# Gate product in four column strips, and token groups ahead of the experts' weights, in a fused attention and mixture-of-experts kernel

**Trace summary.** One profiled execution on the slowest core, in us unless ns is written; L12 is line 12 of the kernel. 1 busy time (PEld: TensorE's weight loads), 2 busy tenths in 40 slices (PEclk: granted clock), 3 DMA queues, 4 the chain that ended last, 5 costly groups with the idle time before them and its releaser, 6 DMA issues. The chain is left out here.

```text
span 1318.8 us, 31499 instructions
## 1 busy us (share of the span) xinstructions
PE 1197.9 (91%) x8222; PEld 843.9 (64%) x8223; DVE 1038.3 (79%) x2816; ACT 698.9 (53%) x1453; POOL 595.0 (45%) x774
## 2 busy tenths in 40 slices
PE   3689999999999999999999697999999999999995
PEld 2377777777777777777777564555545555555553
DVE  4578888888888888888888437998977777777774
ACT  1767767677676776767677444333223333333332
POOL 2255555555555554554555100677413444334433
PEclk9899999999999999999999798999999999999997
DMA  6578686776867768677686643444843333333332
GB/s 174 163 242 288 237 290 233 258 268 244 291 223 278 253 246 292 235 277 248 246 288 234 225 127 104 129 116 137 202 81 54 55 55 56 56 56 55 55 55 28
DMA packets 105188, 235.88 MB, mean 179 GB/s; under 512 B 24536, under 2 KB 65248, under 8 KB 96704
## 3 DMA queue, kind: packets, MB, share of 16 engines
q1 hardware_dynamic: 89984, 211.23, 48.4%
q0 software_dynamic: 15168, 24.23, 9.4%
HBM read 124.43 MB, written 110.99 MB: 179 GB/s over the span
## 5 line engine op out<-in xcount | busy, mean ns | idle before, releaser
L411 ACT ACTIVATE S<-S,low 128x128 f32<-128x128 f32 (+3 forms) x515 | 289.5, 563 | 188.3 <-DVE low L534 176.1
L541 DVE COPY PT<-pT 128x512 f32<-128x512 f32 (+1 forms) x352 | 224.3, 637 | 70.5 <-PE pT L712 66.6
L1500 PE MATMUL ph<-W,xT 128*128 x568 | 268.9, 596 | 0.0
L534 DVE CUSTOM_DVE_ANT_0 S<-pK,R 128x128 f32<-128x128 f32 (+3 forms) x516 | 241.9, 478 | 4.6 <-issue 2.7
L704 PE MATMUL pK<-kz,qz 128*128 128x128 f32 (+3 forms) x516 | 199.1, 391 | 23.7 <-DVE low L534 23.0
L712 PE MATMUL pT<-ident,S 128*128 128x128 f32 x1280 | 203.8, 279 | 8.7 <-ACT S L411 5.5
L1056 POOL DMA_INDIRECT out_dram<-y_both,add_idx x71 | 119.1, 1678 | 201.4 <-DMA out_dram<-y_both,add_idx 185.6
L405 ACT ACTIVATE E<-pE 128x512 f32<-128x512 f32 (+1 forms) x364 | 199.1, 548 | 5.2 <-PE pE L698 3.4
L1222 DVE TENSOR_TENSOR u<-ph,B 128x512 f32<-128x512 f32 x206 | 139.7, 687 | 58.7 <-PE ph L1500 49.4
L712 PEld LDWEIGHTS pT<-ident,S 128*128 128x128 f32 x1280 | 146.6, 141 | 37.5 <-issue 21.4
L357 POOL TENSOR_SCALAR_AFFINE_SELECT R<-R 128x512 f32<-128x512 f32 x130 | 82.4, 634 | 169.5 <-DMA R<-rel 155.4
(11 more groups left out here) (174 smaller groups left out, 1884.7 us busy)
## 6 DMA issues: line engine op xcount, KB each, us to landing
rel<-E SPq DMA_DIRECT2D x33, 1024.0 KB, 4.8
R<-rel SPq DMA_DIRECT2D x33, 1024.0 KB, 5.6
rel<-E SPq DMA_DIRECT2D x33, 768.0 KB, 4.0
R<-rel SPq DMA_DIRECT2D x33, 768.0 KB, 6.6
rel<-E SPq DMA_DIRECT2D x33, 512.0 KB, 2.9
R<-rel SPq DMA_DIRECT2D x33, 512.0 KB, 4.8
scratch<-in_L_ffn_w_dram SPq DMA_DIRECT2D x40, 256.0 KB, 2.9
xrow<-slot_rows SPq DMA_DIRECT2D x71, 128.0 KB, 2.0
```

The lines of the kernel that those rows point to most:

```text
L411: nc.scalar.activation(s, s, ACT.Exp, bias=low[i][:, h:h + 1], scale=-1.0).then_inc(expd, 1)
L534: nc.vector.tensor_tensor_reduce(out=S[i][:, h, :], in0=pK[h % 2][:, 0:WIDTH[i]], in1=R[i][:, h, :], scale=-SCALE, scalar=-MASKED, op0=ALU ...
L541: nc.vector.tensor_copy(PT[n % 2][:, h:h + len(hs), 0:i + 1, :], place(n, h)[:, 0:len(hs) * (i + 1), :].rearrange("p (h j) q -> p h j q", ...
L1500: return nc.tensor.matmul(ph[k][:], rows, W13[:, e, c, at:at + F2], start=(c == 0), stop=(c == KD - 1))
```

**Old kernel.**

| | us |
|---|---|
| kernel, median of 3 runs (lowest, highest) | 1324.28 (1323.54, 1325.64) |
| profiled execution, time of its own | 1320.53 |
| its span | 1318.8 |
| PE busy in the span | 1197.9 (91%) |
| DVE busy | 1038.3 (79%) |
| ACT busy | 698.9 (53%) |
| passage: attention's last write to first tile's sums on DVE | 740 to 818 |

**Computes.**

```python
x = x + tanh(g_xattn) * attention(layernorm(x), ctx, ctx)     # 8 x 512 tokens of 256, 16 heads
xt = layernorm(x).reshape(-1, 256)
logits = xt @ gate_w.T                                        # 8 experts
scores = softmax(logits)
idx = top_k(scores + gate_b, 2)[1]                            # two experts for each token
a = swiglu((xt @ w1.T + b1) * (xt @ w3.T + b3))               # 512 columns, in pairs
routed = sum over the chosen experts of score * (a @ w2.T + b2)
shared = swiglu((xt @ sw1.T + sb1) * (xt @ sw3.T + sb3)) @ sw2.T + sb2
out = x + tanh(g_ffn) * (routed + shared)
```

**Modification.** The gate's weights (stationary) are padded to 32 columns with zeros, in the memory of a table that is filled later. Four products write four strips of 32 output rows of one bank, each for two tiles: one gate step serves eight tiles. The eviction takes 128 rows x 256 columns, and the way back is one product for four tiles (two for the eight), whose moving operand picks eight rows of each strip from the identity. The token groups start before expert 0's weights, and each expert's transposes in the loop are those of one expert earlier; the work of expert 5 now stands behind the loop. The square root of the variance moves in front of the third piece's eviction, the gate's weights are copied ahead of the root, the first expert's loads are issued ahead of the shared biases, and later the first two row loads of the routed tiles ahead of the load of slot data. The exponential stands between the evictions of expert 4's third and fourth piece.

```diff
-        by_expert = [g_lin[0:EXPERTS, :], y_both[0:EXPERTS, :]]
+        by_expert = [g, lin]
+        gateT = tok_slots[:].rearrange("p t k -> p (t k)").rearrange("p (k m) -> p k m", k=KD)
+        AHEAD = 3
@@ sync
-            sp.dma_start(B13[:, SHARED, 0:F2], row(t.sb1, F2)).then_inc(bias_in, 16)
-            ...
-            with sp.Fori(0, EXPERTS) as e:
-                (five loads)
+            weights(0)
+            sp.dma_start(B13[:, SHARED, 0:F2], row(t.sb1, F2)).then_inc(bias_in, 16)
+            ...
+            with sp.Fori(1, EXPERTS) as e:
+                weights(e)
...
+            for n in range(2):
+                sp.dma_start(xrow[n][:], slot_rows[P * n:P * n + P, 0:D]).then_inc(x_in[n], 16)
             with nc.allow_non_contiguous_dma("a slot's weights and token are nine words"):
                 sp.dma_start(slot_info[:], info).then_inc(info_in, 16)
-            for n in range(2):
-                ...
@@ scalar
-                nc.scalar.activation(by_expert[i], pG[i][0:EXPERTS, :], ACT.Copy).then_inc(gate_out, 1)
+                nc.scalar.activation(by_expert[j % 2], pG[j % 2][:, 0:2 * P], ACT.Copy).then_inc(gate_out, 1)
             for q in range(PIECES):
+                if q == 2:
+                    act.wait_ge(ln2_var, 1)
+                    nc.scalar.activation(rstd[:], var[:], ACT.Sqrt).then_inc(ln2_root, 1)
                 evict_piece(q, SHARED, q + 1)
-            act.wait_ge(ln2_var, 1)
-            nc.scalar.activation(rstd[:], var[:], ACT.Sqrt).then_inc(ln2_root, 1)
-            evict_expert(0)
-            with act.Fori(0, EARLY) as e:
+            for e in range(EARLY):
                 copy_pair(2 * e)
-                evict_expert(e + 1, range(2))
-                copy_logits(2 * e, 0)
+                evict_expert(e, range(AHEAD))
                 copy_pair(2 * e + 1)
-                evict_expert(e + 1, range(2, PIECES))
-                copy_logits(2 * e + 1, 1)
+                evict_expert(e, range(AHEAD, PIECES))
+                copy_logits(e)
+            evict_expert(EARLY, range(3))
             act.wait_ge(shifted, 1)
             nc.scalar.activation(score, expo, ACT.Exp).then_inc(exps, 1)
+            evict_expert(EARLY, range(3, PIECES))
@@ tensor
-            def gate_group(j):
+            def gate_pairs(j):
                 for i in range(2):
-                    pe.wait_ge(x4_out[i], j + 1)
+                    pe.wait_ge(x4_out[i], 2 * j + 2)
                 for k in range(KD):
-                    last = nc.tensor.matmul(pG[j % 2][0:EXPERTS, :], gateT[:, k, :], xnT[:, GROUP * j:GROUP * j + GROUP, k, :],
-                                            start=(k == 0), stop=(k == KD - 1))
+                    for r in range(HS):
+                        tile = 2 * HS * j + 2 * r
+                        last = nc.tensor.matmul(pG[j % 2][ROWS * r:ROWS * (r + 1), 0:2 * P], gateT[:, k, :], xnT[:, tile:tile + 2, k, :],
+                                                start=(k == 0), stop=(k == KD - 1))
...
             def back(j):
-                for r in range(GROUP):
-                    at = GROUP * EXPERTS * j + EXPERTS * r
-                    last = nc.tensor.matmul(pL[:, at:at + EXPERTS], by_expert[j % 2][:, r * P:(r + 1) * P],
-                                            ident[0:EXPERTS, 0:EXPERTS], start=True, stop=True)
+                pick_rows = ident[:].rearrange("p (r m) -> p r m", r=HS)[:, :, 0:EXPERTS]
+                at = 2 * HS * EXPERTS * j
+                here = pL[:, at:at + 2 * HS * EXPERTS].rearrange("p (r s e) -> p s r e", r=HS, s=2)
+                for s in range(2):
+                    last = nc.tensor.matmul(here[:, s], by_expert[j % 2][:, s * P:(s + 1) * P], pick_rows, start=True, stop=True)
...
-            expert_weights(0)
-            pe.wait_ge(gateT_out, 1)
             for e in range(EARLY):
                 turn_group(2 * e, 0)
-                expert_weights(e + 1, range(2))
-                gate_group(2 * e)
+                expert_weights(e, range(AHEAD))
                 if e:
-                    back(2 * e - 1)
+                    back(e - 1)
                 turn_group(2 * e + 1, 1)
-                back(2 * e)
-                expert_weights(e + 1, range(2, PIECES))
-                gate_group(2 * e + 1)
-            expert_weights(EARLY + 1, range(1))
-            back(2 * EARLY - 1)
-            expert_weights(EARLY + 1, range(1, PIECES))
+                expert_weights(e, range(AHEAD, PIECES))
+                if e == 0:
+                    pe.wait_ge(gateT_out, 2)
+                gate_pairs(e)
+            expert_weights(EARLY, range(1))
+            back(EARLY - 1)
+            expert_weights(EARLY, range(1, PIECES))
+            expert_weights(EARLY + 1)
             pe.wait_ge(chosen, 1)
```

More of the change, by code:

```diff
@@ L841, in ffn @@
         B2 = sb("B2", [P, SETS, D])
-        gateT = sb("gateT", [P, KD, EXPERTS])
         ones = sb("ones", [P, P])
@@ L979, in _, with weights @@
         def _(sp):
-            sp.dma_start(B13[:, SHARED, 0:F2], row(t.sb1, F2)).then_inc(bias_in, 16)
-            sp.dma_start(B13[:, SHARED, F2:], row(t.sb3, F2)).then_inc(bias_in, 16)
-            sp.dma_start(B2[:, SHARED, :], row(t.sb2, D)).then_inc(bias_in, 16)
-            with sp.Fori(0, EXPERTS) as e:
+            def weights(e):
                 for q in range(PIECES):
@@ L989, in _ @@
                     sp.dma_start(piece[q], src.rearrange("(c p) d -> p c d", p=P)).then_inc(piece_in[q], 16)
+            weights(0)
+            sp.dma_start(B13[:, SHARED, 0:F2], row(t.sb1, F2)).then_inc(bias_in, 16)
+            sp.dma_start(B13[:, SHARED, F2:], row(t.sb3, F2)).then_inc(bias_in, 16)
+            sp.dma_start(B2[:, SHARED, :], row(t.sb2, D)).then_inc(bias_in, 16)
+            with sp.Fori(1, EXPERTS) as e:
+                weights(e)
             def biases(e):
@@ L1001, in _ @@
             info = slot_rows[0:DUMP, D:ROW].rearrange("(t p) c -> p t c", p=P)
+            for n in range(2):
+                sp.dma_start(xrow[n][:], slot_rows[P * n:P * n + P, 0:D]).then_inc(x_in[n], 16)
             with nc.allow_non_contiguous_dma("a slot's weights and token are nine words"):
                 sp.dma_start(slot_info[:], info).then_inc(info_in, 16)
-            for n in range(2):
-                sp.dma_start(xrow[n][:], slot_rows[P * n:P * n + P, 0:D]).then_inc(x_in[n], 16)
             for e in range(EXPERTS - 2, EXPERTS):
@@ L1082, in copy_pair, with copy_logits @@
                                      ACT.Copy).then_inc(x4_out[1], 1)
-            def copy_logits(j, i):
+            def copy_logits(j):
                 act.wait_ge(gate_mm, j + 1)
-                nc.scalar.activation(by_expert[i], pG[i][0:EXPERTS, :], ACT.Copy).then_inc(gate_out, 1)
+                nc.scalar.activation(by_expert[j % 2], pG[j % 2][:, 0:2 * P], ACT.Copy).then_inc(gate_out, 1)
             for q in range(PIECES):
+                if q == 2:
+                    act.wait_ge(ln2_var, 1)
+                    nc.scalar.activation(rstd[:], var[:], ACT.Sqrt).then_inc(ln2_root, 1)
                 evict_piece(q, SHARED, q + 1)
-            act.wait_ge(ln2_var, 1)
-            nc.scalar.activation(rstd[:], var[:], ACT.Sqrt).then_inc(ln2_root, 1)
-            evict_expert(0)
-            with act.Fori(0, EARLY) as e:
+            for e in range(EARLY):
                 copy_pair(2 * e)
-                evict_expert(e + 1, range(2))
-                copy_logits(2 * e, 0)
+                evict_expert(e, range(AHEAD))
                 copy_pair(2 * e + 1)
-                evict_expert(e + 1, range(2, PIECES))
-                copy_logits(2 * e + 1, 1)
+                evict_expert(e, range(AHEAD, PIECES))
+                copy_logits(e)
+            evict_expert(EARLY, range(3))
             act.wait_ge(shifted, 1)
             nc.scalar.activation(score, expo, ACT.Exp).then_inc(exps, 1)
+            evict_expert(EARLY, range(3, PIECES))
             with act.Fori(EARLY + 1, EXPERTS) as e:
@@ L1174, in _ @@
             nc.vector.tensor_scalar(var[:], mean_var[:, :, 1], EPS, None, ALU.add).then_inc(ln2_var, 1)
+            nc.vector.memset(tok_slots[:], 0.0).then_inc(gateT_out, 1)
+            dve.wait_ge(gateT_out, 1)
+            dve.wait_ge(gateT_mm, 1)
+            nc.vector.tensor_copy(gateT[:, :, 0:EXPERTS], pY[:, 0:KD * EXPERTS].rearrange("p (k e) -> p k e", k=KD)).then_inc(gateT_out, 1)
             dve.wait_ge(ln2_root, 1)
@@ L1201, in _ @@
             normalize(0, 0)
-            dve.wait_ge(gateT_mm, 1)
-            nc.vector.tensor_copy(gateT[:].rearrange("p k e -> p (k e)"), pY[:, 0:KD * EXPERTS]).then_inc(gateT_out, 1)
             normalize(1, 1)
@@ L1232, in per_token @@
                 return a.broadcast_to([P, *by_token])
-            dve.wait_ge(logits, TILES // GROUP)
+            dve.wait_ge(logits, EARLY)
             dve.wait_ge(const_in, 16)
@@ L1426, in turn_pair @@
                 pe.wait_ge(xn2_done, GROUP * j + 2 * i + 2)
```

(2 more changed lines are left out.)

**Forecast.** TensorE was taken to bound the passage between attention and the feed-forward loop. Shorter periods (-18.5) and earlier start (-5.9), less 2 us each for half clock, Exp, and ACT, DVE and weights, gave -18.4: 1306 us, range 1302 to 1312.

**After the run.** Faster: a run takes 1.5% less time than it did.

| | before | changed |
|---|---|---|
| kernel, median of four runs (lowest, highest), us | 1323.91 (1323.47, 1325.64) | 1305.06 (1304.66, 1305.45) |
| profiled execution, its own time | 1320.53 | 1304.81 |
| its span | 1318.8 | 1303.1 |

The ratio is 0.9854 with a 95% interval of 0.9838 to 0.9869, or 18.85 us between the medians. The two profiled executions lie only 15.7 us apart. That of before was 3.4 us faster than the median of its kernel, so the traces are compared stage by stage and not by their spans. Each kernel has one trace, so what a trace shows of a stage holds for one execution.

The account below looks back on a forecast made before the run.

Parts of the forecast that it names:

- PE bounds the loop, so its time is what counts: Between first token transpose and first routing reduction, TensorE works 10.04 of each expert's 10.06 us, so time removed is gained.
- The strips run side by side, 0.85 us for 16 records: Gate product in 32-column strips: four products run concurrently, 16 records of 256 columns taking about 0.85 us instead of 3.44.
- the forecast gain of 2.6: Gate product of each expert: 2.6 us of TensorE time saved by moving to strips of 32 columns.
- The way back falls from about 1 us twice per expert to 0.45: Product back after the gate: two 128-row loads with short streams replace eight records per group, gaining 1.5 us per expert.
- Period 5.4 us, 18.5 us over four experts, 2 of them lost to the half clock and 2 to DVE, ACT and the loads: Expert loop: period falls from 10.06 to about 5.4 us, gaining 18.5; half clock and other engines or weights cost 2 each.
- Token groups start 5.9 us earlier: Before the loop: without expert 0 ahead and with the root two us earlier, first transposes start near 747.6, gaining 5.9 us.
- One more expert's transposes behind the logits are free: After the loop: one more expert's transposes fall into PE's idle time during routing, at no cost.
- Exp delayed by 2 us: Routing after the logits: Exp stands behind three evictions and the 1.28 us table load, losing 2 us.
- DVE's chain decides the passage's end, so the rest shifts whole: Routing chain after 795.12: unchanged on DVE, it sets the passage's end, so everything later shifts by the full gain.
- The swapped loads before the routed tiles are worth under 0.5 us: Before the routed tiles: issuing the loads in swapped order gains under 0.5 us.

**Why the prediction was right, and where its sum was not.**

Forecast were 1306 us (1302 to 1312); measured were 1305.06. The main cause is TensorE time taken out of a stretch that TensorE bounds: the period of one expert fell from 10.06 to 5.48 us, PE was busy in all of it before and after, and the new products alone, in the old order, brought the kernel from 1323.77 to 1306.54 us. The new order with the old products gave 2.5 us.

- *PE bounds the loop, so its time is what counts.* Right. With each gate product done twice (0.86 us more per expert, four times) the kernel took 1308.57 us, 3.5 more than the changed one, and in its trace the logits were ready 3.5 us later.
- *The strips run side by side, 0.85 us for 16 records.* Right: a second set of 16 took 0.87 us, against an estimated 3.4 one after the other (16 times half the 0.43 us step of a 512-column record). In the loop the first set held PE for 1.00 us and not 0.85, but the old product had held it for 3.62 per expert and not 3.44, so the forecast gain of 2.6 stood. The Trainium skill, page "TensorE: Matmul & The Clock Gate", section "Why this matters for your kernels", says that narrow outputs put at partitions 32j run concurrently, and gives a gain of 2.38 for three strips of 512 columns. The trace agrees on the concurrency, and its four strips of 256 columns reach 3.9 (3.4 over 0.87).
- *The way back falls from about 1 us twice per expert to 0.45.* Right in kind, 0.37 in size, for 0.98 twice before, and what is left of the period shrank by 0.4. With one product for each tile it held PE for 1.71 us, and the period was 6.82 instead of 5.48 us. The Trainium skill, page "TensorE: Matmul & The Clock Gate", section "LDWEIGHTS (loading the stationary operand)", has the load's time go by its columns and not by its rows, by its formula 107 ns for 128 columns. The traces agree in that rows add nothing: products with an 8-row operand stepped at 0.122 us, with a 128-row operand and 8 moving columns at 0.107. So covering four tiles with one load was the way to gain, and using more rows was free.
- *Period 5.4 us, 18.5 us over four experts, 2 of them lost to the half clock and 2 to DVE, ACT and the loads.* From the first token transpose to the first reduction of the logits the time fell from 41.63 to 25.83 us, by 15.8; forecast were 14.5. The granted clock was half from about 749.1 to 752.5, and the first expert's period took 6.96 us, 1.5 more than a regular one. The waits were smaller than allowed for: the second period took 6.66 us, 1.2 more, of which PE waited 1.0 for DVE, which had stood still 2.75 us in the midst of a normalization, waiting for nothing that the profile shows. That stop had been there before (2.51 us), and little of it was felt in a period of 10 us. Weight loads, with the DMA rate at 225 to 229 GB/s instead of 137, cost the two last periods nothing.
- *Token groups start 5.9 us earlier.* 6.2 measured, counted from attention's end. The new order with the old products turned this into a gain of just 2.5 us in the time: its trace shows 2.6 of the 6.2 us gone again before the logits were done. PE ran at half clock for 3.4 us in the first expert's period (10.83 us instead of 9.62) and for 3.4 us more in the second (11.60 instead of 10.06), and then the late Exp took 2.1 us.
- *One more expert's transposes behind the logits are free.* Right: PE, idle for 5.55 us before the counting product, was idle for 3.68 after the change.
- *Exp delayed by 2 us.* Right: 2.15 (from 1.37 to 3.52 us between the two reductions). With Exp ahead of all evictions the distance was 1.37 again and the kernel took 1301.1 us; part of that gain is the clock's, as PE had the full clock in the chain's one product and in the first tiles' products there, and half in the changed kernel.
- *DVE's chain decides the passage's end, so the rest shifts whole.* This is the step that missed. The chain ended 19.9 us earlier, but the first sigmoid of the shared loop only 18.1 us earlier. PE ran at half clock again from 796.9 to 800.2, just in the first tiles' products, and DVE waited for them. From the chain's last step to that sigmoid it took 2.51 us before, 4.34 in the changed kernel and 2.47 to 3.06 in five variants (the kernel before with the new products alone, and the changed kernel with one part put back, moved or doubled), in none of which the clock was low there. The first products, the chain's last step and the sigmoid in the kernel before, then the same with DVE's longest wait in the changed kernel:

```profile
815.12 6.28 PE L1500 MATMUL ph<-W,B 128*128 128x512 f32 x14 [0.78 <-ACT W2T L1072]
818.12 0.20 DVE L1312 CAST expert_id<-expert_of 128x71 uint32<-128x71 f32 x1
820.63 0.42 ACT L1112 ACTIVATE sig<-g_lin 128x256 f32<-128x256 f32 x1 [4.27 <-DVE g_lin L1333]
```

```profile
796.34 7.97 PE L1513 MATMUL ph<-W,B 128*128 128x512 f32 x14 [0.78 <-ACT W2T L1078]
799.21 0.20 DVE L1321 CAST expert_id<-expert_of 128x71 uint32<-128x71 f32 x1
801.77 0.69 DVE L1231 TENSOR_TENSOR u<-ph,B 128x512 f32<-128x512 f32 x1 [1.38 <-PE ph L1513]
803.55 0.42 ACT L1119 ACTIVATE sig<-g_lin 128x256 f32<-128x256 f32 x1 [5.97 <-DVE g_lin L1342]
```

  The windows of the changed kernel:

```profile
793.00:794.00 1.00, 0.16 (x2) 0.00 (x0) 0.93 (x3) 0.78 (x2) 0.00 (x0) 1.00 0.70 237
794.00:795.00 1.00, 0.75 (x5) 0.52 (x6) 0.93 (x3) 0.00 (x0) 0.00 (x0) 1.00 0.13 45
795.00:796.00 1.00, 0.56 (x4) 0.32 (x4) 0.90 (x4) 0.91 (x2) 0.00 (x0) 1.00 0.00 0
796.00:797.00 1.00, 0.66 (x2) 0.42 (x3) 0.79 (x6) 0.98 (x2) 0.00 (x0) 0.95 0.00 0
797.00:798.00 1.00, 1.00 (x3) 0.48 (x2) 0.86 (x5) 0.59 (x1) 0.00 (x0) 0.50 0.06 16
...
799.00:800.00 1.00, 1.00 (x2) 0.33 (x1) 0.67 (x3) 0.00 (x0) 0.00 (x0) 0.50 0.00 0
800.00:801.00 1.00, 1.00 (x3) 0.42 (x2) 0.40 (x1) 0.00 (x0) 0.00 (x0) 0.84 0.00 0
801.00:802.00 1.00, 1.00 (x3) 0.38 (x2) 0.23 (x1) 0.00 (x0) 0.00 (x0) 1.00 0.00 0
```

  The 1.8 us lost here and the 1.3 us gained over the forecast in the loop nearly cancel; that the sum came out so close (18.4 us forecast, 18.85 measured, 17.3 to 21.4 by the interval) is in part luck.
- *The swapped loads before the routed tiles are worth under 0.5 us.* No gain is to be seen. The row loads were issued without the long stop (1.73 us for two, 13.13 before), but the stop moved to the bias loads behind the slot data (17.11 us from the first to the last of six, their own waits included, 8.18 before), and PE's one wait for a row load stayed at 2.6 us. It was not tried alone. With the new products but the old order of loads, PE waited 0.32 us for the first row and 2.21 for the third, 2.5 in all, against 2.62 for the third alone in the changed kernel: what the swap saved at the first row was paid at the third.

What stays open: in single traces the way from the third routed row's transpose to the last add takes 343.0 us before and 343.6 to 345.0 in the changed kernel and all variants. The profiled execution of before was faster than all of its timed ones, so this may be variation between executions; it was not followed.

**What to carry to other kernels.**

Where an engine is busy in the whole of a loop's period, write down what it spends on each product: narrow outputs in strips and one small product for several tiles took 4.2 us out of 10.06, four times, and with these products alone the kernel was 16.3 to 17.2 us faster, so nearly all of it reached the time. After such a cut ask at once what bounds the new period; doubling the cheapened product is a short test: here 3.4 us more work made the kernel 3.5 us slower. Read it in the trace as well, as the half clock fell in one kernel and not in the next, and moved a milestone by 1.8 us. And when work is moved behind a result, look at which engine answers for that result: an activation queued behind three evictions and a table load cost 2.15 us of waiting, which came back when it was put first.

**What the runs showed of the hardware.**

TensorE's granted clock fell to half not only after an idle time. With the old product in the new order it fell from 2.4 to 1.2 GHz near 764.7 and stayed there until about 768, while PE was busy for the whole of every microsecond; it had done transposes, gate products and small 8 x 8 products just before, without a pause. In the changed kernel it fell at 796.9 after three microseconds in which PE was busy for 0.16, 0.75 and 0.56 of each, and stayed low for 3.3 us under full load; the five variants kept the full clock in those products, one of them after microseconds with shares of 0.02, 0.67, 1.00 and 0.28. A forecast for a stretch of mixed small work should keep a term for one such stretch: about 1.7 us, an estimate from half of the 3.3 to 3.4 us that either stretch lasted.

A product with a stationary operand of 128 rows and 8 moving columns stepped at 0.107 us, and one with 8 rows and 8 columns at 0.122: filling the rows made it no dearer.
